# Queries and keys of an attention kernel in two float32r parts, heads on two halves of the partitions

**Profiler page.** One profiled execution on the slowest core, in us unless ns is written; L12 is line 12 of the kernel. 1 busy time (PEld: TensorE's weight loads), 2 busy tenths in 40 slices (PEclk: granted clock), 3 DMA queues, 4 the chain that ended last, 5 costly groups with the idle time before them and its releaser, 6 DMA issues.

```text
span 470.3 us, 8997 instructions
## 1 busy us (share of the span) xinstructions
PE 437.6 (93%) x2464; PEld 168.0 (36%) x2507; DVE 360.9 (77%) x666; ACT 326.8 (69%) x671; POOL 128.7 (27%) x234
## 2 busy tenths in 40 slices
PE   5578999999999999999994999999999999999996
PEld 3343333334333333334331333433433343422322
DVE  4799989977888788877883668887788878888602
ACT  4304876786768867787773687778777886778783
POOL 5225721253023421163020341206211351200010
PEclk8769999999999999999998799999999999999999
DMA  5677441255324553346234054243622554230101
GB/s 177 189 225 188 180 128 48 64 158 174 85 84 109 208 135 85 83 146 186 83 81 107 31 184 129 83 126 120 184 73 75 141 196 112 81 81 7 29 24 47
DMA packets 54052, 54.62 MB, mean 116 GB/s; under 512 B 7136, under 2 KB 46464, under 8 KB 54000
## 3 DMA queue, kind: packets, MB, share of 16 engines
q1 hardware_dynamic: 54000, 54.00, 39.7%
HBM read 30.33 MB, written 23.27 MB: 114 GB/s over the span
## 4 chain that ended last, share of the span: by engine, by line
PE 83%; DVE 9%; issue 4%; ACT 3%; DMA 1%; POOL 0%; DVEq 0%; ACTq 0%; POOLq 0%
PE ps_u L297 25%; PE ps_m L281 23%; PE ps_e L287 22%; DVE negmax L659 4%; PE ps_side L239 4%; PE ps_side L236 3%; ACT probs L535 2%; PE ps_side L253 1%; PE ps_side L227 1%; DVE stats L638 1%; DVE xn L759 1%; DVE xn L651 1%; PE ps_m L306 1%; DMA x_all<-in_x 1%; PE ps_m L236 0%
## 5 line engine op out<-in xcount | busy, mean ns | idle before, releaser
L659 DVE TENSOR_REDUCE negmax<-ps_m 128x1 f32<-128x512 f32 x512 | 317.4, 682 | 69.2 <-PE ps_m L281 69.1
L535 ACT ACTIVATE probs<-ps_e 128x512 f32<-128x512 f32 x512 | 270.6, 602 | 69.4 <-PE ps_e L287 54.4
L281 PE MATMUL ps_m<-k_stack,q_stack 96*128 96x512 bf16 x512 | 197.1, 387 | 17.2 <-DMA k_stack<-k_scratch 5.9
L287 PE MATMUL ps_e<-q_stack,k_stack 128*128 128x512 bf16 x469 | 178.0, 383 | 4.1 <-issue 2.5
L297 PE MATMUL ps_u<-probs,v_ones 128*32 128x512 f32 x992 | 133.6, 611 | 0.1
L287 PEld LDWEIGHTS ps_e<-q_stack,k_stack 128*128 128x128 bf16 x512 | 49.3, 98 | 163.6 <-ACT probs L535 86.5
L281 PEld LDWEIGHTS ps_m<-k_stack,q_stack 96*128 96x128 bf16 x512 | 50.2, 98 | 62.1 <-DVE negmax L659 25.5
L824 POOL TENSOR_TENSOR max_parts<-negmax,zero 128x16 bf16<-128x16 f32 x32 | 7.0, 220 | 195.5 <-DVE negmax L659 195.5
L531 ACT ACTIVATE u_sb<-ps_u 128x512 f32<-128x512 f32 x31 | 18.5, 597 | 26.0 <-PE ps_u L297 26.0
L297 PEld LDWEIGHTS ps_u<-probs,v_ones 128*32 128x32 f32 x992 | 19.6, 108 | 43.6 <-issue 29.5
L813 POOL TENSOR_TENSOR parts<-qk_f,parts 128x512 bf16<-128x512 f32 x14 | 16.2, 1154 | 27.7 <-ACT parts L506 27.7
(11 more groups left out here) (110 smaller groups left out, 269.9 us busy)
## 6 DMA issues: line engine op xcount, KB each, us to landing
q_stack<-q_scratch SPq DMA_DIRECT2D x32, 288.0 KB
k_stack<-k_scratch SPq DMA_DIRECT2D x32, 288.0 KB
q_scratch<-parts SPq DMA_DIRECT2D x21, 384.0 KB, 3.5
k_scratch<-parts SPq DMA_DIRECT2D x21, 384.0 KB, 3.0
w_sb<-in_w SPq DMA_DIRECT2D x16, 256.0 KB, 5.0
u_scratch<-u_sb SPq DMA_DIRECT2D x112, 18.0 KB
heads<-u_scratch SPq DMA_DIRECT2D x7, 256.0 KB, 4.4
rden_all<-r_scratch SPq DMA_DIRECT2D x7, 256.0 KB, 3.2
```

What stands on the lines that cost most here:

```text
L281: nc.tensor.matmul(ps_m[:, tile_bank(r, tile), :], q_stack[0:MAX_ROW, g, i, c * P:(c + 1) * P], k_stack[0:MAX_ROW, g, i, :], start=True, s ...
L287: nc.tensor.matmul(ps_e[:, tile_bank(r, tile), :], k_stack[:, g, i, c * P:(c + 1) * P], q_stack[:, g, i, :], start=True, stop=True).then_i ...
L535: nc.scalar.activation(probs[:, s % 2, i, c, :], ps_e[:, tile_bank(r, tile), :], ACT.Exp, scale=float(HD) ** -0.5).then_inc(e_done, 1)
L659: nc.vector.tensor_reduce(negmax[:, g % 2, C * i + c:C * i + c + 1], ps_m[:, tile_bank(r, tile), :], AX_X, ALU.max, negate=True).then_inc( ...
```

**Starting point.**

| | before |
|---|---|
| time, median of 3 (lowest to highest) | 471.69 us (471.45 to 472.21) |
| span of the profiled execution | 470.3 us |
| TensorE matmul busy | 437.6 us, 93% |
| VectorE busy | 360.9 us, 77% |
| ScalarE busy | 326.8 us, 69% |
| GpSimd busy | 128.7 us, 27% |
| chain that ended last: TensorE, VectorE, ScalarE | 83%, 9%, 3% |
| DMA moved | 54.62 MB, 39.7% of 16 engines' span on the main queue |

**Task.**

```python
xn = _layernorm(x)                                  # x: (8, 512, 128)
q, k, v = split_heads(xn @ Wq), split_heads(xn @ Wk), split_heads(xn @ Wv)   # 16 heads of 8
v_r = einsum('bhnd,sd->bhns', v, rope)
scores = softmax(einsum('bhnd,bhmd->bhnm', q, k) / sqrt(8))
out = einsum('bhns,st->bhnt', scores @ v_r, rope)
attn = out.reshape(8, 512, 128) @ Wo + bo
ffn = (xg @ W1^T + b1) @ W2^T + b2                  # one W1, W2 for each sequence
result = x + attn + ffn
```

**Change tried.** Each query and key value becomes two float32r parts in place of three bf16 ones: 2 x 2 x 8 = 32 rows, and the rows of the stack up to the two rows of the maximum are 48. Stacks are float32 tensors with two heads in one column range: even heads have their rows from partition 0, odd heads from partition 64. An `m_tile` matmul contracts over 48 rows and an `e_tile` matmul over 50, in place of 96 and 128. Each has the same 128 x 512 output as before, and the order of TensorE's instructions is unchanged; neighbours in it (`e_tile` of head n, `m_tile` of head n + 7) lie on opposite halves. The splits need one subtraction on GpSimd (on VectorE for the first sequence) in place of three operations; a split maximum takes two in place of four. Each store of parts takes two DMAs in place of three, each load of a stack two in place of one, and each write of the maxima two in place of one. The transpose of the maxima is float32 in place of bf16.

```diff
-NP3 = 3
-ROWS = NP3 * NP3 * HD
-MAX_ROW = 96
+NP = 2
+ROWS = NP * NP * HD
+MAX_ROW = 48
+HALF = 64
-ONES_PAIR = float(np.array([0x3F803F80], np.uint32).view(np.float32)[0])
...
         qk_f = sb("qk_f", [P, 2, T], F32)
-        qk_r = sb("qk_r", [P, 2, T], F32)
-        parts = sb("parts", [P, 2, NP3, T], BF16)
-        q_stack = sb("q_stack", [P, NG, GH, T], BF16)
-        k_stack = sb("k_stack", [P, NG, GH, T], BF16)
+        parts = sb("parts", [P, 2, NP, T], F32)
+        q_stack = sb("q_stack", [P, NG, GH // 2, T], F32)
+        k_stack = sb("k_stack", [P, NG, GH // 2, T], F32)
         v_stage = sb("v_stage", [P, C, H, HD], F32)
         zero16 = sb("zero16", [P, GH * C], F32)
-        max_r = sb("max_r", [P, GH * C], F32)
-        max_parts = sb("max_parts", [P, 2, P // (GH * C), GH * C], BF16)
-        max_rows = sb("max_rows", [NP3 * GH * C, P], BF16)
+        max_parts = sb("max_parts", [P, 2, P], F32)
+        max_rows = sb("max_rows", [NP * GH * C, P], F32)
         probs = sb("probs", [P, 2, GH, C, T], F32)
...
-        q_dram = nc.dram_tensor("q_scratch", [H, HD, NP3, NP3, T], BF16).ap()
-        k_dram = nc.dram_tensor("k_scratch", [H, HD, NP3, NP3, T], BF16).ap()
+        q_dram = nc.dram_tensor("q_scratch", [H, HD, NP, NP, T], F32).ap()
+        k_dram = nc.dram_tensor("k_scratch", [H, HD, NP, NP, T], F32).ap()
         u_dram = nc.dram_tensor("u_scratch", [H, HD + 1, T], F32).ap()
...
                 side(index)
-                pe.wait_ge(max_split, 4 * G + 4)
-                nc.tensor.transpose(ps_side[:, 0:P // 2].bitcast(BF16),
-                                    max_parts[:, parity, :, :].rearrange("p a n -> p (a n)"), ident_b[:, :]
-                                    ).then_inc(side_mm, 1)
+                pe.wait_ge(max_split, 2 * G + 2)
+                nc.tensor.transpose(ps_side[:, 0:P], max_parts[:, parity, :], ident[:, :]).then_inc(side_mm, 1)
...
+            def rows(stack, n, g, i):
+                first = HALF * (i % 2)
+                return stack[first:first + n, g, i // 2, :].bitcast(F32R)
+
             def m_tile(b, r, g, i, c):
                 free_bank(m_done, b, tile)
-                nc.tensor.matmul(ps_m[:, tile_bank(r, tile), :], q_stack[0:MAX_ROW, g, i, c * P:(c + 1) * P],
-                                 k_stack[0:MAX_ROW, g, i, :], start=True, stop=True).then_inc(m_ready, 1)
+                nc.tensor.matmul(ps_m[:, tile_bank(r, tile), :], rows(q_stack, MAX_ROW, g, i)[:, c * P:(c + 1) * P],
+                                 rows(k_stack, MAX_ROW, g, i), start=True, stop=True).then_inc(m_ready, 1)
                 free_bank(e_done, b, tile)
-                nc.tensor.matmul(ps_e[:, tile_bank(r, tile), :], k_stack[:, g, i, c * P:(c + 1) * P],
-                                 q_stack[:, g, i, :], start=True, stop=True).then_inc(e_ready, 1)
+                nc.tensor.matmul(ps_e[:, tile_bank(r, tile), :], rows(k_stack, MAX_ROW + NP, g, i)[:, c * P:(c + 1) * P],
+                                 rows(q_stack, MAX_ROW + NP, g, i), start=True, stop=True).then_inc(e_ready, 1)
...
             act.wait_ge(cleared, 3)
-            nc.scalar.activation(q_stack[64:P, :, :, :].rearrange("p g i t -> p (g i t)").bitcast(F32),
-                                 zero16[64:P, 0:1].to_broadcast([P - 64, NG * GH * T // 2]), ACT.Copy
+            nc.scalar.activation(q_stack[:, :, :, :].rearrange("p g i t -> p (g i t)").bitcast(F32R),
+                                 zero16[:, 0:1].to_broadcast([P, NG * GH * T // 2]), ACT.Copy
                                  ).then_inc(cleared, 1)
             start_evac("xnT", [(xnT[:, :], at["xnT"])])
-            start_evac("q", [(parts[:, 0, 0, :], at["q"])])
-            start_evac("k", [(parts[:, 1, 0, :], at["k"])])
+            start_evac("q", [(parts[:, 0, 0, :].bitcast(F32R), at["q"])])
+            start_evac("k", [(parts[:, 1, 0, :].bitcast(F32R), at["k"])])
             start_evac("v", [(v_stage[:, :, :, :].rearrange("p c h d -> p (c h d)"), at["v"])])
...
                 dve.wait_ge(m_ready, TILES * b + (tile + 1))
-                nc.vector.tensor_reduce(negmax[:, g % 2, C * i + c:C * i + c + 1], ps_m[:, tile_bank(r, tile), :],
+                column = 2 * C * (i % 2) + C * (i // 2) + c
+                nc.vector.tensor_reduce(negmax[:, g % 2, column:column + 1], ps_m[:, tile_bank(r, tile), :],
                                         AX_X, ALU.max, negate=True).then_inc(m_done, 1)
...
                 dve.wait_ge(start_act, 2 + o)
-                nc.vector.tensor_tensor(qk_r[:, o, :], at[job], parts[:, o, 0, :],
-                                        ALU.subtract).then_inc(start_split, 1)
-                dve.wait_ge(start_split, 3 * o + 1)
-                nc.vector.tensor_copy(parts[:, o, 1, :], qk_r[:, o, :]).then_inc(start_split, 1)
-                dve.wait_ge(start_split, 3 * o + 2)
-                nc.vector.tensor_tensor(parts[:, o, 2, :], qk_r[:, o, :], parts[:, o, 1, :],
+                nc.vector.tensor_tensor(parts[:, o, 1, :], at[job], parts[:, o, 0, :],
                                         ALU.subtract).then_inc(start_split, 1)
             nc.vector.tensor_tensor(gram[:, :], at["gram"][:, 0:P], mask_sb[:, :], ALU.mult).then_inc(start_dve, 1)
-            nc.vector.tensor_copy(ident_b[:, :], ident[:, :]).then_inc(start_dve, 1)
             dve.wait_ge(x1_in, 16)
...
         def _(pool):
-            def split_qk(count, o):
+            def split_qk(o):
                                         ALU.subtract).then_inc(qk_split, 1)
-                nc.gpsimd.tensor_tensor(qk_r[:, o, :], qk_f[:, o, :], parts[:, o, 0, :],
-                                        ALU.subtract).then_inc(qk_split, 1)
-                pool.wait_ge(qk_split, count + 2)
-                nc.gpsimd.tensor_tensor(parts[:, o, 2, :], qk_r[:, o, :], parts[:, o, 1, :],
-                                        ALU.subtract).then_inc(qk_split, 1)
                 pool.wait_ge(m_done, 16 * G + 16)
-                nc.gpsimd.tensor_tensor(max_parts[:, parity, 0, :], negmax[:, parity, :], zero16[:, :],
+                columns = max_parts[:, parity, 0:NP * GH * C].rearrange("p (h a n) -> p h a n", h=2, a=NP)
+                values = negmax[:, parity, :].rearrange("p (h n) -> p h n", h=2)
+                nc.gpsimd.tensor_tensor(columns[:, :, 0, :].bitcast(F32R), values,
+                                        zero16[:, :].rearrange("p (h n) -> p h n", h=2),
                                         ALU.add).then_inc(max_split, 1)
-                pool.wait_ge(max_split, 4 * G + 1)
-                nc.gpsimd.tensor_tensor(max_parts[:, parity, 1, :], negmax[:, parity, :], max_parts[:, parity, 0, :],
-                                        ALU.subtract).then_inc(max_split, 1)
-                nc.gpsimd.tensor_tensor(max_r[:, :], negmax[:, parity, :], max_parts[:, parity, 0, :],
-                                        ALU.subtract).then_inc(max_split, 1)
-                pool.wait_ge(max_split, 4 * G + 3)
-                nc.gpsimd.tensor_tensor(max_parts[:, parity, 2, :], max_r[:, :], max_parts[:, parity, 1, :],
+                pool.wait_ge(max_split, 2 * G + 1)
+                nc.gpsimd.tensor_tensor(columns[:, :, 1, :], values, columns[:, :, 0, :],
                                         ALU.subtract).then_inc(max_split, 1)
...
-                sp.dma_start(stack[0:ROWS, g, :, :], scratch[GH * g:GH * g + GH].rearrange("h d a e t -> (d a e) h t")
-                             ).then_inc(stack_in[g], 16)
+                for p in range(2):
+                    sp.dma_start(stack[HALF * p:HALF * p + ROWS, g, :, :],
+                                 scratch[GH * g + p:GH * g + GH:2].rearrange("i d a e t -> (d a e) i t")
+                                 ).then_inc(stack_in[g], 16)
...
-                for e in range(NP3):
+                for e in range(NP):
                     sp.dma_start(q_dram[h0:h1, :, :, e, :].rearrange("h d a t -> (h d) a t"),
-                for a in range(NP3):
+                for a in range(NP):
                     sp.dma_start(k_dram[h0:h1, :, a, :, :].rearrange("h d e t -> (h d) e t"),
                 sp.wait_ge(side_evac, index + 1)
-                sp.dma_start(q_stack[MAX_ROW:MAX_ROW + NP3, g, :, :].rearrange("a i (c t) -> a (i c) t", c=C),
-                             max_rows[:, :]).then_inc(max_in[g], 16)
+                for p in range(2):
+                    first = HALF * p + MAX_ROW
+                    sp.dma_start(q_stack[first:first + NP, g, :, :].rearrange("a i (c t) -> a (i c) t", c=C),
+                                 max_rows[GH * C * p:GH * C * (p + 1), :]).then_inc(max_in[g], 16)
...
```

More of the change, by code:

```diff
@@ L34 @@
 BF16 = mybir.dt.bfloat16
+F32R = mybir.dt.float32r
 ALU = mybir.AluOpType
@@ L87, in build @@
         ident = sb("ident", [P, P], F32)
-        ident_b = sb("ident_b", [P, P], BF16)
         ones = sb("ones", [P, P], F32)
@@ L330, in step @@
                     if i == 0:
```

(40 more changed lines are left out.)

**Outcome.** Run time went up by 2.7%.

| | before | after |
|---|---|---|
| time, median of 4 runs (lowest to highest) | 471.95 us (471.45 to 472.95) | 484.87 us (482.54 to 486.53) |
| ratio of the times, 95% interval | | 1.027 (1.023 to 1.030) |
| span of the profiled execution | 470.3 us | 481.8 us |
| TensorE matmul busy | 437.6 us, 93% | 439.9 us, 91% |
| VectorE busy | 360.9 us, 77% | 361.0 us, 75% |

What follows compares the result with a forecast made beforehand. The prediction took TensorE to bound the kernel from 100 us on, with VectorE the bound after the change. Its sum was 472 - 43 (overlap) - 2 (shorter split), about 427 us, with a range of 405 to 468.

Steps and rivals of the forecast that it cites:

- the expected 43 us: From 100 us on: 273.4 us of VectorE work takes about 312 us, 43 us less.
- VectorE already sets the pace from 30 to 100 us; that stretch gains next to nothing: From 30 to 100 us: VectorE, 91% busy, sets the pace, so the change gains next to nothing there.
- Neighbours on opposite halves run together: Score matmuls: neighbours contract over opposite halves of the array's rows, write different banks and can overlap.
- Four pairs of 0.22 us, 0.88 us for a head: Each head's score matmuls: four pairs of 0.22 us replace 1.76 us, 0.88 us less, over 90 us for roughly 105 heads.
- VectorE filled to 87 or 88%: From 100 us on: VectorE becomes the bound, filled to 87 or 88%, through three banks TensorE leaves unfilled; 43 us less.
- The shorter split saves about 2 us: On the path to the first scores: the shorter split saves about 2 us more.
- The other side: matmuls do not overlap and each pays 0.03 us for its weight load: Roughly 840 score matmuls: no overlap, unhidden float32 weight load, some 0.03 us each, 25 us more, about 495 us; slower 0.20.

**Why the prediction was wrong.**

**Main cause.** The forecast was 427 us by overlap of score matmuls; the kernel came out 12.9 us slower. What made it slower is TensorE's clock. The change's score matmuls contract over 48 or 50 rows in place of 96 or 128. In both kernels the clock falls to 1.2 GHz at 22 to 23 us, in or just behind TensorE's wait for the first stacks. In the changed kernel it then stays there to 71.0 us instead of 32.5 us, though TensorE is busy for 44.9 of the 45 us from 27 to 72 us (for 28.6 us of them with score matmuls, the first 28 of them alone and not in pairs). With only the first 28 score matmuls made 128 rows high again, still float32r, the changed kernel took 472.3 us instead of 484.9. With only the first 28 score matmuls of the kernel before cut from 96 to 64 rows, still bf16, it took 481.0 us instead of 472.3. The rest of the loss is not parted; a lone float32r matmul of 48 rows also takes longer than a bf16 one at the same clock (0.72 us against 0.43 us at 96 rows). And in the steady part the expected 43 us did not come at all: a sequence takes 52.3 us as it did before.

**"VectorE already sets the pace from 30 to 100 us; that stretch gains next to nothing."** This is the step that failed on the side of the loss. It put the stretch at nothing by taking the granted clock for given. The count of matmuls was the same and the engine just as busy; the height of each decided, and VectorE fell from 41.2 to 28.7 us of work between 27 and 72 us.

**"Neighbours on opposite halves run together."** Right. Both matmuls of a pair start within 0.01 us. With every score matmul on one half, no pairs, the period was 59.0 us, so the overlap is worth 6.7 us a sequence.

**"Four pairs of 0.22 us, 0.88 us for a head."** Too small. Measured are 0.24 us within a run of pairs and 0.33 to 0.34 us for its first and its last. The first 0.10 us is float32r's: with the same rows read as bf16 it is gone. The last is that of leaving the 64-row form (going from matmuls of at most 64 rows to taller ones), which bf16 pays too; the old kernel paid it ahead of the chunk only, not ahead of side matmuls. A side matmul in the middle of a run now costs both edges, and the transpose of the maxima, float32 now and bf16 before, itself takes 0.26 us of the order (217.38 to 217.64) in place of 0.06 us (163.47 to 163.53). With the maxima and exponentials taken over half the columns, so that TensorE hardly waited for them, it still needed 48.2 us for a sequence. By that the change could have given 4 us a sequence, not the 6 that stood in the sum (43 us over seven).

**"VectorE filled to 87 or 88%."** This is the step that failed on the side of the gain. It stayed at 82% (42.9 of 52.3 us). The prediction said that TensorE would leave three banks unfilled in chunks and side matmuls, but priced that by an assumed share of busy time instead of walking one head. Walked, it is a chain: matmul 0.44 us, its exponential 0.60 us, the fourth matmul that waits for this bank 0.63 us, the gaps, and the chunk 1.00 us, 2.74 us in all. It is only 0.11 us less than a head took before, and the period shows no gain at all; that the edges at the side matmuls take it back was not tested by itself. The four `ps_e` tiles (the score tiles that ScalarE reads) between two chunks share three banks, so faster matmuls only arrive earlier at this wait.

**"The shorter split saves about 2 us."** Right for the first score matmul, which started at 22.99 us instead of 25.74, and wrong for what follows. The fourth needs a bank that VectorE's first maximum frees, and VectorE came to it from its layer norm work at 26.3 us, before at 26.8 us. So the fourth waited 2.54 us and started at 26.91 us instead of 27.44: 0.5 us were saved, and not 2.

**"The other side: matmuls do not overlap and each pays 0.03 us for its weight load."** That the kernel came out slower was forecast here, but by another mechanism, and the 0.03 us stood on no row. The matmuls do overlap. Weight loads became longer (0.19 us in place of 0.10 on average) and stayed hidden within a run: float32r without pairs starts every 0.24 us. "TensorE: Matmul & The Clock Gate" of the Trainium skill, Weight-path perf modes, says that the fast weight load is on for 128 weights of a type other than float32; it does not name float32r, and the longer loads agree if float32r counts as float32.

**What is open.** A matmul of at most 64 rows may also run in another tiling mode of the array than a taller one, as the 0.10 us at the change from one to the other suggests. The runs do not part the height from the mode, nor tell whether the count of rows or the values in them matter. Why the clock stays at 2.4 GHz in the steady part, where half-height pairs are 25.9 of 52.3 us and the rest is full height, is not shown either. Float32r against bf16 at the same height is a difference of 48 against 41 us of low clock, from one profile each.

**What to carry to other kernels.**

When a change makes matmuls contract over fewer rows to run them in pairs, look at the stretches where TensorE's clock has fallen behind a wait and the low matmuls run alone: the clock may be long in coming back, and here that cost more than the pairing gave. Keep the full height there. Before counting on a faster engine, walk one period of its fixed order with the number of banks: if k tiles come between two fixed pieces of work and there are fewer than k banks, the chain through the consumer can set the period. And count the edges of each run of matmuls in the order of instructions: here 0.1 us to enter with float32r and 0.1 us to leave the 64-row form.

**What the runs showed of the hardware.**

- The clock followed the height of the matmuls (or their form), not how busy the engine was: it was 100% busy from 27 to 50 us (23.00 of 23.00 us) and stayed at 1.2 GHz to 71.0 us, 38.5 us longer than before. Cutting 28 bf16 score matmuls from 96 to 64 rows alone moved the rise from 32.5 to 54.6 us. 24 added full-height matmuls of ones did not bring it earlier (79.8 us).
- Half-height matmuls that all run on one half hold it longer than pairs on both: to 122.0 us against 71.0 us in the start, and for 37.5 us against 10.2 us in the middle of the kernel, where every version waits for some us and the clock falls once more.
- The granted clock and the length of single matmuls change together when both are counted from the first instruction: the clock rises at 32.5, 71.0 and 54.6 us (before, after, and the kernel before cut to 64 rows), and the first matmul shorter than the slow ones starts at 32.35, 71.15 and 54.53 us. Two clocks read from different origins look like a lag.
- In a run, float32r matmuls of 512 columns start 0.24 us apart, as bf16 pairs of 48 and 50 rows do (0.22 us for full-height bf16), and two on opposite halves start together.
- The first float32r matmul of a run costs 0.10 us more, at 48 rows and at 128; leaving the 64-row form costs 0.10 us in either type.
